# Layer-0 attention: scores of two key tiles in one group of twelve matrix products

## What was changed

Each score bank now holds two key tiles side by side, so one group has twelve products and there are four groups a batch. The exponential of a tile reads its half of the bank, and group i waits for the exponentials of both tiles of group i-1. The orders of PE and ACT are rearranged to suit: on PE the query projection goes ahead of the second group, and the two tiles' value products follow one another; on ACT the float16 copy of the context columns goes ahead of the third tile's exponentials, and those of the sixth tile go ahead of the second half of the keys.

```diff
--- before.py
+++ after.py
@@ -812,7 +812,7 @@
                 def front_k(m, p, i):
                     if i == 0:
                         act.wait_ge(s1_ksq, count(2 * m))
-                        act.wait_ge(scores, count(8 * (m - 1)))
+                        act.wait_ge(scores, count(4 * (m - 1)))
                     act.wait_ge(proj_ready, 4 * m + 2 + i)
                     act.activation(kT[:, i, :], RB[1 - i][:], ACT.Copy, scale=1.0 / WSCALE)
                     act.activation(kTs[p][0][:, i, :], RB[1 - i][:], ACT.Copy, scale=1.0 / WSCALE).then_inc(freed_act, 1)
@@ -825,14 +825,14 @@
 
                     pair, jt = divmod(i, 4)
                     act.wait_ge(pv, count(8 * m + i - 3))
-                    act.wait_ge(scores, 8 * m + i + 1)
+                    act.wait_ge(scores, 4 * m + i // 2 + 1)
                     if i == 0:
                         act.wait_ge(s1_rr, m + 1)
                     act.sem_inc(g["carried_a"], 1)
                     for x in range(2):
                         h = 2 * pair + x
                         b = maskf[:, ds(m, 1), jt] if jt < 2 else bias[:, 0:1]
-                        act.activation(pm[x][:, jt, :], SC[x][:, 0:S], ACT.Exp, bias=b,
+                        act.activation(pm[x][:, jt, :], SC[x][:, jt % 2 * S:(jt % 2 + 1) * S], ACT.Exp, bias=b,
                                        scale=rr[p][:, jt * 4 + h:jt * 4 + h + 1]).then_inc(exps, 1)
 
                 def tail_cols(m):
@@ -852,10 +852,10 @@
                         tail_cols(n - 1)
                     if front:
                         front_ctx_cols(n + 1)
+                        front_ctx_high(n + 1)
                     if core:
                         exps_of(n, q, 2)
                     if front:
-                        front_ctx_high(n + 1)
                         front_q_tokens(n + 1)
                     if core:
                         exps_of(n, q, 3)
@@ -867,10 +867,10 @@
                         front_k(n + 1, 1 - q, 0)
                     if core:
                         exps_of(n, q, 4)
+                        exps_of(n, q, 5)
                     if front:
                         front_k(n + 1, 1 - q, 1)
                     if core:
-                        exps_of(n, q, 5)
                         exps_of(n, q, 6)
                     if tail:
                         rt.act_cols(act, n - 1, TA[:].rearrange("p (k s) -> p k s", k=KC))
@@ -1167,16 +1167,18 @@
 
                 def score(m, p, i):
 
-                    pair, jt = divmod(i, 4)
-                    pe.wait_ge(exps, count(16 * m + 2 * i))
+                    pair, both = divmod(i, 2)
+                    pe.wait_ge(exps, count(16 * m + 4 * i))
                     if i == 0:
                         pe.wait_ge(q_low, m + 1)
                         pe.wait_ge(k_low, 2 * m + 2)
-                    for x, w in PASSES:
-                        for half in range(2):
-                            lo = half * D
-                            ins = pe.matmul(SC[half][:, 0:S], kTs[p][w][lo:lo + D, pair, jt * P:(jt + 1) * P],
-                                            qTs[p][x][lo:lo + D, pair, :], start=x + w == 0, stop=x == 1)
+                    for t in range(2):
+                        jt = 2 * both + t
+                        for x, w in PASSES:
+                            for half in range(2):
+                                lo = half * D
+                                ins = pe.matmul(SC[half][:, t * S:(t + 1) * S], kTs[p][w][lo:lo + D, pair, jt * P:(jt + 1) * P],
+                                                qTs[p][x][lo:lo + D, pair, :], start=x + w == 0, stop=x == 1)
                     ins.then_inc(scores, 1)
 
                 def products(m, p, i):
@@ -1222,49 +1224,39 @@
                         turn_ctx(f)
                     if tail:
                         turn_o(m)
+                    if isinstance(n, int) and n == -1:
+                        pe.wait_ge(w_low, len(split) + 1)
+                    if front:
+                        project_q(f)
                     if core:
                         score(n, q, 1)
                         products(n, q, 0)
-                    if isinstance(n, int) and n == -1:
-                        pe.wait_ge(w_low, len(split) + 1)
-                    if front:
-                        project_q(f)
-                    if core:
-                        score(n, q, 2)
                         products(n, q, 1)
                     if tail:
                         project_o(m)
-                    if core:
-                        score(n, q, 3)
+                    if front:
+                        project_k(f, 0)
+                    if core:
+                        score(n, q, 2)
                         products(n, q, 2)
-                    if front:
-                        project_k(f, 0)
-                    if core:
-                        score(n, q, 4)
                         products(n, q, 3)
                     if front:
                         project_k(f, 1)
-                    if core:
-                        score(n, q, 5)
                     if tail:
                         pe.wait_ge(s2_read, m + 1)
                     if within(n - 2, B):
                         rt.pe_prefix(pe, n - 2, TB[:, 128:128 + (T + 1) * E].rearrange("p (t e) -> p t e", t=T + 1))
-                    if core:
+                    if front:
+                        project_v_ctx(f)
+                    if core:
+                        score(n, q, 3)
                         products(n, q, 4)
-                    if front:
-                        project_v_ctx(f)
-                    if core:
-                        score(n, q, 6)
                     if tail:
                         rt.pe_turn(pe, m, TA[:].rearrange("p (k s) -> p k s", k=KC))
                     if core:
                         products(n, q, 5)
                     if front:
                         project_v_lat_key_sums(f)
-                    if core:
-                        score(n, q, 7)
-                    if front:
                         turn_q(f)
                     if core:
                         products(n, q, 6)
```

More of the change, by code:

```diff
@@ L1224, in step @@
                         turn_o(m)
-                    if core:
-                        score(n, q, 1)
-                        products(n, q, 0)
                     if isinstance(n, int) and n == -1:
@@ L1232, in step @@
                     if core:
-                        score(n, q, 2)
+                        score(n, q, 1)
+                        products(n, q, 0)
                         products(n, q, 1)
@@ L1236, in step @@
                         project_o(m)
-                    if core:
-                        score(n, q, 3)
-                        products(n, q, 2)
                     if front:
@@ L1242, in step @@
                     if core:
-                        score(n, q, 4)
+                        score(n, q, 2)
+                        products(n, q, 2)
                         products(n, q, 3)
@@ L1252, in step @@
                         rt.pe_prefix(pe, n - 2, TB[:, 128:128 + (T + 1) * E].rearrange("p (t e) -> p t e", t=T + 1))
-                    if core:
-                        products(n, q, 4)
                     if front:
@@ L1257, in step @@
                     if core:
-                        score(n, q, 6)
+                        score(n, q, 3)
+                        products(n, q, 4)
                     if tail:
```

## The computation

```python
def _L0_xattn_ref(x, latents, mask, ...):        # x: context, 16 x 256 x 192; latents: 16 x 256 x 256
    xn, ln = layernorm(x, ln_x_g, ln_x_b), layernorm(latents, ln_l_g, ln_l_b)
    q = ln @ Wq.T
    kv = jnp.concatenate([xn @ Wkv.T, ln @ Wlkv.T], axis=1)   # 512 keys: 256 context, 256 latent
    k, v = kv[..., :INNER], kv[..., INNER:]
    q, k, v = split_heads(q), split_heads(k), split_heads(v)  # 4 heads of 64
    qn, kn = rmsnorm(q, qn_g) * SCALE, rmsnorm(k, kn_g)
    attn = jnp.einsum('bhid,bhjd->bhij', qn, kn)
    attn = softmax(where(full_mask, attn, -max))
    out = jnp.einsum('bhij,bhjd->bhid', attn, v)
    return out.reshape(b, m, INNER) @ Wo.T + bo
...
x = x + jnp.tanh(g_xattn[0]) * _L0_xattn_ref(ctx_768, _layernorm(x), mask, ...)
x = x + jnp.tanh(g_ffn[0]) * _L0_ffn_ref(_layernorm(x), ...)   # its router is also run in the phase shown
...
```

## Where the time went without the edit

| | us |
|---|---|
| median of 3 runs | 1219.15 |
| lowest and highest run | 1216.03 and 1219.25 |
| span of the profiled execution, first to last instruction (no other time is kept for that execution) | 1215.7 |
| PE busy in the span | 1032.3 (85%) |
| DVE busy | 743.2 (61%) |
| ACT busy | 569.4 (47%) |
| POOL busy | 448.3 (37%) |
| PE busy from 240 to 270 us, one of the stretches of attention 0 | 28.60 of 30.00 |
| DVE, ACT and POOL busy in the same stretch | 23.95, 19.27, 19.70 |

### One profiled run, no edit

How to read it: one execution, slowest core, us unless ns; L and a number is a source line. 1 busy time by engine, 2 the same in 40 slices (tenths; PEclk the granted TensorE clock), 3 DMA queues, 4 the chain that set the end, 5 groups by cost and what they waited for, 6 DMA issues and landing times. The chain is left out here.

```text
span 1215.7 us, 29944 instructions
## 1 busy us (share of the span) xinstructions
PE 1032.3 (85%) x7991; PEld 810.2 (67%) x7992; DVE 743.2 (61%) x2370; ACT 569.4 (47%) x1311; POOL 448.3 (37%) x549
## 2 busy tenths in 40 slices
PE   1999999999999962999999999956888788189996
PEld 1687777877777751777777777745667677156664
DVE  4667777877778763344444443334878886446664
ACT  3567666666665640445544444322444444023332
POOL 2445666566665532000000000024677774212222
PEclk9799999999999975999999999988989998589999
DMA  4113221122211213344444433334633331444441
GB/s 136 33 39 105 87 63 57 60 85 76 74 57 45 72 49 95 96 127 125 128 126 126 128 94 85 86 94 162 209 117 111 126 105 53 113 105 103 109 113 50
DMA packets 153537, 116.26 MB, mean 96 GB/s; under 512 B 87695, under 2 KB 141249, under 8 KB 153218
## 3 DMA queue, kind: packets, MB, share of 16 engines
q1 hardware_dynamic: 112082, 57.46, 17.5%
q10 hardware_dynamic: 30816, 28.63, 7.7%
q0 software_dynamic: 10576, 29.41, 7.0%
HBM read 51.82 MB, written 45.92 MB: 80 GB/s over the span
## 5 line engine op out<-in xcount | busy, mean ns | idle before, releaser
L1461 PE MATMUL e_first<-w_high,e_z_cols 128*128 x824 | 175.1, 315 | 21.3 <-DMA e_z_cols<-z_rows 21.0
L1560 DVE SCALAR_TENSOR_TENSOR e_hidden<-e_first,e_act_out 128x352 f32<-128x352 f32 x103 | 54.1, 525 | 164.9 <-ACT e_act_out L1506 164.1
L1192 PE MATMUL a_out<-a_v_ones,a_probs 128*128 128x65 f32 x1024 | 138.8, 279 | 0.0
L1192 PEld LDWEIGHTS a_out<-a_v_ones,a_probs 128*128 128x128 f32 x1024 | 125.1, 193 | 14.7 <-issue 14.7
L1677 POOL IOTA a_first_numbers<- 128x2 int32 x1 | 0.1, 124 | 339.9 <-POOLq L70 339.9
L522 POOL DMA_INDIRECT z_rows<-r_z_halves,r_slot_idx x96 | 96.3, 1003 | 66.1 <-issue 32.7
L1461 PEld LDWEIGHTS e_first<-w_high,e_z_cols 128*128 128x128 f16 x824 | 81.0, 98 | 57.3 <-issue 21.8
L1565 DVE TENSOR_TENSOR e_hidden_low<-e_hidden_cols,e_hidden_high 128x384 f16<-128x384 f32 (+1 forms) x142 | 84.3, 593 | 48.3 <-ACT e_hidden_high L1515 48.2
L1506 ACT ACTIVATE e_act_out<-e_first 128x352 f32<-128x352 f32 x103 | 47.8, 464 | 135.3 <-PE e_first L1461 135.3
L835 ACT ACTIVATE a_probs<-a_scores,a_latent_bias,a_k_scales 128x256 f32<-128x256 f32 x128 | 65.3, 561 | 94.8 <-PE a_scores L1178 71.8
L1461 PE MATMUL e_first<-w_low,e_z_cols 128*128 x412 | 96.0, 315 | 0.0
(11 more groups left out here) (338 smaller groups left out, 2770.2 us busy)
## 6 DMA issues: line engine op xcount, KB each, us to landing
y_rows<-e_y_rows ACTq DMA_DIRECT2D x103, 128.0 KB, 1.7
w_stage<-in_v ACTq DMA_DIRECT2D x64, 128.0 KB, 2.3
w_stage_first<-in_w SPq DMA_DIRECT2D x18, 352.0 KB
a_ctx_in<-in_ctx SPq DMA_DIRECT2D x32, 192.0 KB, 3.0
e_token_rows<-z_rows ACTq DMA_DIRECT2D x39, 129.0 KB, 2.3
residual<-in_x SPq DMA_DIRECT2D x16, 256.0 KB, 2.9
z_rows<-r_z_halves SPq DMA_DIRECT2D x16, 256.0 KB, 2.2
a_y_shared<-y_rows SPq DMA_DIRECT2D x16, 256.0 KB, 2.9
```

What stands on the lines that cost most here:

```text
L1192: ins = pe.matmul(O[t][:, h * (D + 1):(h + 1) * (D + 1)], pm[x][:, jt, t * P:(t + 1) * P], va[p][:, jt, h, :], start=i + x == 0, stop=i + ...
L1461: ins = pe.matmul(GU[p][f][:, 0:F], x[z][:, k, :], w[:, ds(off, F)], start=(k == 0 and x is xh and w is wh), stop=(k == KC - 1 and x is xl))
L1560: v.scalar_tensor_tensor(hs[p][:], GU[p][1][:, 0:F], 1.0 / WSCALE, act_out[:], ALU.mult, ALU.mult).then_inc(hidden_done, 1)
```

## Timing with the edit

Run time stayed within half a per cent, up by 0.42%.

The changed kernel took 1222.48 us (median of 15 runs, 1215.98 to 1227.22), the kernel before 1217.12 us in as many runs beside it (1214.31 to 1220.23). The ratio is 1.0042, with a 95% interval of 1.0026 to 1.0058: slower by 0.4%, where 0.3% faster was forecast. The profiled execution's span is 1220.7 us.

A forecast was written before the change was run, and what follows sets the result against it. A ring through ACT, DVE and PE was taken to close each step, with DVE moving its end. PE's terms cancelled (0.8 + 0.4 - 1.3); DVE's gain over 13 steps gave 1219 - 6 = 1213 us, between 1204 and 1224.

The forecast's parts named there:

- the old waits of PE: In attention 0, PE's waits for the score bank and output columns were to go, about 0.8 us a batch.
- a hole of 1.3 us: On PE ahead of the query projection, a new wait for DVE's remainder of the latent columns, 1.3 us a step.
- fewer group boundaries: On PE, four score group boundaries removed, each counted as 0.1 us lost: 0.4 us a batch back.
- DVE ends the step: On DVE, work through router, residual, tokens and values follows in order, so up to 0.5 us a step comes back.
- the earlier copy on ACT: The float16 context copy, ahead of an exponential, was to remove DVE's 0.60 us idle before its remainder of those columns.
- 13 steps of 0.5 us less making 6 us less: Over some 13 full steps of attention 0, up to 0.5 us each, about 6 us off the kernel's time.
- The way to slower: PE ends the step behind the query projection's wait, tokens late: 0.8 us a step lost, about 1230 us; slower's chance 0.19.

## Looking back

### Why the prediction was wrong

The main cause of the outcome is TensorE's clock. The new order leaves the end of each pipeline step of attention 0 so thin on PE, with a short wait and products of few columns, that the granted clock falls to half (1.2 GHz instead of 2.4) in some of the steps: four falls, together 37.5 us long, between 180 and 410 us, where the kernel before ran at full clock in its trace. With nothing added but four otherwise useless products at that place, the same kernel took 1210.86 us instead of 1222.48, its clock stayed at full in that stretch, and it was 0.6% faster than the kernel before (ratio 0.9936, 0.9902 to 0.9970). With the eighth tile's six score products put back there alone, it took 1212.24 us (0.9941, 0.9914 to 0.9969), at full clock too.

The clock that each run lists points the same way, so it is not a matter of one trace. The mean granted clock of a whole launch was 0.927 in the median of the changed kernel's 15 runs, 0.939 with the scores put back, 0.942 with the four products and 0.941 in the kernel before. Among the runs of the changed kernel the fastest, 1215.98 us, has the highest clock, 0.940, and the slowest, 1227.22 us, the lowest, 0.919.

Point by point:

- That the old waits of PE go was right: those for the bank of the scores and for the output columns left the list from 100 to 400 us, and the one for the tokens with them (5.9, 3.8 and 5.4 us before).
- That a hole of 1.3 us opens ahead of the query projection, where PE waits for DVE to make the remainder of the latent columns, was right: 15.3 us in 11 times, 1.4 us each.
- That fewer group boundaries give back 0.4 us a batch on PE is shown by no run as time gained. With the copy on ACT put back where it was, a full-clock step took 25.89 us, longer than the 25.56 us before the change.
- That DVE ends the step, and that the earlier copy on ACT takes out its 0.60 us of idle time, up to 0.5 us a step and 6 us in all, was right in kind and nearly in size: clean steps, those without a fall, took 25.14 us against 25.56, 0.42 us each, and with that one move on ACT undone they took 25.89 us. Over 13 steps the gain was 4.8 us, read from the kernel with the scores put back, whose clock stayed up. The two kernels that kept the clock up took 1212.24 and 1210.86 us, and 1213 was forecast. Both have the hole ahead of the query projection.
- The step that failed is the one from the steps' length to the time, 13 steps of 0.5 us less making 6 us less: it took the step at full clock for all steps and had no term for the clock. In its place the runs showed falls that cost 9.5 us in this stretch (335.5 us against 326.0 with the scores put back), more than the order gained. The prediction followed who waits last and not what PE does meanwhile. PE now comes early to the query transposes and waits there up to 0.5 us for DVE to empty the values' bank. Before, the eighth tile's scores stood in that place, and the wait ahead of the transposes was 0.14 us or less in every step. Around it stand products with 2, 8 or 65 columns. A thin stretch off the path that sets the end, for which the sum had nothing, cost the clock.
- The way to slower that the prediction named, PE ending the step behind the new hole and 0.8 us lost in each, is not what happened: with the hole in place a clean step was 0.42 us shorter than before. Nor does the hole start the falls: with twelve products filling it there were still falls (six of them, 27.2 us), and the kernel took 1219.45 us, level with the one before (0.9997, 0.9969 to 1.0026). All of these falls, and the four of the changed kernel, began ahead of the hole. That the time came out slower, as this way had it, is for another reason than it gave.

The balance closes. From the third to the sixteenth and last group of latent transposes, with which each step begins, the kernel before took 330.8 us, the changed one 335.5 us, and the one with the eighth tile's scores put back 326.0 us (66.6 to 392.6). So, if the kernel with the scores put back stands for the new order at full clock, the gain of the order is 4.8 us in this stretch and the falls cost 9.5; the net 4.7 us is most of the 5.4 us between the medians. With the four products in their place the stretch took 326.6 us (66.9 to 393.5).

The Trainium skill, in "TensorE: Matmul & The Clock Gate", section "A second HAM failure mode: psum-queue depth-cycling", tells of a kernel in which PE idled for very short times between groups of matmuls, often enough that its clock swung between the two levels. The trace agrees in kind: no listed wait of PE between 100 and 400 us was over 1.6 us, and filling the one of 0.45 us ended the swings. One fall, in the kernel with the hole filled, came with PE hardly idle ahead of it (0.02 us before the query transposes), so idling is not all of it here.

What stays open: why only some steps bring a fall (four of the thirteen, all with the same order of work, and four of the eight in which PE's wait ahead of the query transposes is listed); how much the hole ahead of the query projection, just behind, prolongs a fall; and whether the wait or the small products around it weigh more, since both experiments that helped filled the wait with dense products, and a fall without the wait was seen only once.

### What to carry to other kernels

When a reordering takes dense matrix products out of a stretch where PE also waits or runs products with few columns, look at the granted clock there and not only at who waits last: such a stretch, with a wait of 0.45 us that the sum of the waits on the path left out, cost more here (9.5 us) than the reordering gained (4.8 us). Compare steps at full clock with the mean step; if they differ, look whether the clock has taken the difference. The cheap test is to put a few dense products, useful ones if there are any, into the wait: if the kernel gets faster with more work and its granted clock stays up, the clock was the cause.

### What the runs showed of the hardware

- Added work made the kernel faster, by keeping TensorE's granted clock at 1.00 instead of 0.96 from 60 to 400 us: four products of 256 columns in each step, 0.60 us in the trace, took 11.6 us off 1222.48 us.
- Busy time hides a fall of the clock. In the stretch from 186.3 to 196.6 us PE was busy 9.82 of 10.30 us with 52 products; in the stretch ahead of it, 9.80 us with 98. The weight loads hide it too: busy 8.37 us with 50 against 8.88 us with 97.
- The same order of work ran at full clock in most steps and at half in stretches of others: three of the four falls of the changed kernel were 10.2 us long, one 6.8 us; with the hole ahead of the query projection filled there were six, of 3.4 or 6.8 us.
- Short waits go with the falls but aren't needed for one: ahead of the fall at 138.7 us in the kernel with the hole filled, PE stood idle for 0.02 us before the query transposes.
